# Beta as a row of h in the last stage, and another order of the fused routing, in a ViT mixture-of-experts kernel

**Profile.** The page is one execution under the profiler, slowest core; times in us unless marked ns, Lnnn a source line. Parts: engine busy times, 40 slices in busy tenths (PEclk is TensorE's granted clock), DMA queues, the critical chain, the costliest instruction groups (busy, mean ns, idle before and its releaser), DMA issues. The chain is left out here.

```text
span 3277.9 us, 65460 instructions
## 1 busy us (share of the span) xinstructions
PE 2877.0 (88%) x22516; PEld 1942.0 (59%) x22516; DVE 2206.0 (67%) x4835; ACT 1816.1 (55%) x3711; POOL 1648.2 (50%) x2249
## 2 busy tenths in 40 slices
PE   3999499999999999999999999999833999995999
PEld 3988456656555555555655655555422888885222
DVE  2555567666767676767677777676465888885764
ACT  3555255645454555555555555554434888885653
POOL 0000345537565656565656656565524666664443
PEclk9999699989899998998989999899956999998555
DMA  6664566646464645556466565564354444443983
GB/s 144 169 168 102 72 73 82 82 60 94 74 91 71 90 78 84 79 86 83 80 81 88 80 89 81 78 89 59 62 133 126 131 131 130 132 131 114 266 225 114
DMA packets 328417, 344.38 MB, mean 105 GB/s; under 512 B 46994, under 2 KB 286788, under 8 KB 324516
## 3 DMA queue, kind: packets, MB, share of 16 engines
q1 hardware_dynamic: 297412, 271.67, 47.3%
q0 software_dynamic: 29568, 59.00, 6.3%
q10 hardware_dynamic: 1120, 9.63, 1.0%
HBM read 156.99 MB, written 101.82 MB: 79 GB/s over the span
## 5 line engine op out<-in xcount | busy, mean ns | idle before, releaser
L1375 DVE TENSOR_REDUCE a_mx<-a_sm 128x2 f32<-128x546 f32 x768 | 555.9, 724 | 324.7 <-PE a_sm L953 300.6
L1031 ACT ACTIVATE a_p<-a_st 128x546 f32<-128x546 f32 x768 | 477.2, 621 | 281.2 <-PE a_st L950 271.7
L950 PE MATMUL a_sm<-a_kst,a_qst 96*128 96x273 bf16 x1536 | 381.0, 300 | 114.0 <-DVE a_mx L1375 105.2
L2011 POOL DMA_INDIRECT results_scratch<-x_y,x_rows x304 | 293.8, 967 | 211.3 <-ACT x_y L2102 140.1
L950 PE MATMUL a_st<-a_qst,a_kst 98*128 98x273 bf16 x1536 | 330.4, 299 | 12.2 <-ACT a_p L1031 9.6
L754 POOL TENSOR_SCALAR_AFFINE_SELECT a_p<-a_p 128x508 f32<-128x508 f32 (+1 forms) x384 | 251.0, 681 | 166.2 <-ACT a_p L1031 164.7
L953 PE MATMUL a_sm<-neg_diag,ident_bf 128*128 128x128 bf16 x1536 | 324.0, 230 | 0.0
L950 PEld LDWEIGHTS a_sm<-a_kst,a_qst 96*128 96x128 bf16 x1536 | 155.2, 101 | 263.5 <-DVE a_mx L1375 198.2
L788 POOL DMA_INDIRECT sorted_scratch<-g_x,g_slot_of x264 | 260.5, 987 | 68.8 <-issue 63.2
L832 POOL TENSOR_TENSOR a_parts<-a_qkr,a_parts 96x1092 bf16<-96x1092 f32 x64 | 144.7, 2261 | 264.5 <-DVE a_parts L1174 264.5
L928 PE MATMUL a_work<-a_p,a_vst 128*32 128x273 f32 x3072 | 235.4, 427 | 4.8 <-POOL a_pl L759 4.8
(11 more groups left out here) (307 smaller groups left out, 6834.1 us busy)
## 6 DMA issues: line engine op xcount, KB each, us to landing
a_qst<-a_parts SPq DMA_DIRECT2D x384, 102.4 KB
a_kst<-a_parts SPq DMA_DIRECT2D x384, 102.4 KB
t_pix<-x SPq DMA_DIRECT2D x42, 896.0 KB, 18.8
x_rows<-sorted_scratch SPq DMA_DIRECT2D x76, 416.0 KB, 3.4
f_r<-results_scratch SPq DMA_DIRECT2D x78, 336.0 KB, 8.8
f_h<-mixed_scratch SPq DMA_DIRECT2D x39, 336.0 KB, 6.1
out<-f_y SPq DMA_DIRECT2D x39, 336.0 KB, 3.5
mixed_scratch<-a_hr SPq DMA_DIRECT2D x64, 192.0 KB
```

What stands on the lines that cost most here:

```text
L950: last = pe.matmul(bank[:, t, 0:NT], left[0:rows, h, TILES[t]], right[0:rows, h, 0:NT], start=True, stop=not mask)
L1031: nc.scalar.activation(prob[h // HG][:, h % HG], st[:, :, 0:NT], ACT.Exp).then_inc(exp_done, 1)
L1375: nc.vector.tensor_reduce(mx[:, :, h], sm[:, :, 0:NT], AX.X, ALU.max).then_inc(max_done, 1)
L2011: nc.gpsimd.indirect_dma_start(out=kept["results"][:, :], out_offset=bass.IndirectOffsetOnAxis(ap=rows[b % XB][:, t, E:E + 1].bitcast(I32) ...
```

**Timings so far.**

- median of 3 executions: 3275.75 us (3267.46 to 3281.8)
- the profiled execution: time, span: 3279.65 us, 3277.9 us
- busy share PE, DVE, ACT, POOL: 88%, 67%, 55%, 50%
- mean granted TensorE clock: 0.887
- GB/s in the last three of the page's 40 slices: 266, 225, 114
- transfers of combine (page, part 6): f_r 78, f_h 39, out 39, each 336 KB
- stage attend, by its first and last normalisation: 360.4 to 2252.7 us for 64 images

**Reference program.**

```python
# B = 64 images, 273 tokens each (196 patches + 77 words), E = 192, 12 heads of 16
h = concatenate([tokenize(x), txt], axis=1)
h = h + attention(layernorm(h))              # softmax over 273 keys; patches do not see themselves
x = layernorm(h)                             # 17472 tokens, input of the experts
logits = gelu(x @ w1 + b1) @ w2 + b2         # 8 experts
routing = softmax(logits)
topv, topi = top_k(routing, 2)
gate = topv / (topv.sum() + 1e-8)
moe = sum over the two experts of gate * (gelu(x @ down_w[e] + down_b[e]) @ up_w[e])
out = h + (layer_norm(x + moe) * gamma + beta)
```

**Modification.** In `combine` the buffers of h get a 113th partition that holds beta, and the matrix that they are multiplied by is an identity with a row of ones below it; one matmul does what two did. In `attend` the units `L0`, `L1`, `L2` take the place of `L`; the operations of `choose`, now 40, are dealt out to other heads; `P` comes two heads later; the scatter of the sixth column comes ahead of the third split part.

```diff
-    AT_SHIFTED, AT_EXCLUSIVE, AT_BASE, GATE_OPS = 3, 27, 29, 38
+    AT_SHIFTED, AT_EXCLUSIVE, AT_BASE, GATE_OPS = 5, 29, 31, 40
...
-    ROUTING = [[], ["P", "T0", "T1"], [], [], [], [], [], [], [], ["H0", "H1", "H2"], ["L"], []]
+    ROUTING = [["L2"], ["T0", "T1"], [], ["P"], [], [], [], [], [], ["H0", "H1", "H2"], ["L0"], ["L1"]]
...
-                scatter(st_.s, 2, 2)
+                scatter(st_.s, 2, 3)
                 if st_.core is not None:
                     mask_self(1, st_.core)
-                scatter(st_.s, 4, 1)
+                scatter(st_.s, 5, 1)
                 if st_.front is not None:
                     pool.wait_ge(split, 4 * st_.front[0] + 3)
                     nc.gpsimd.tensor_tensor(parts[:, 2], qk_rest[:], parts[:, 1], ALU.subtract).then_inc(split, 1)
                 if st_.maxima is not None:
                     widen(2, st_.maxima)
-                scatter(st_.s, 5, 1)
...
                 elif kind == "L":
-                    for i in range(G):
-                        pe.wait_ge(work_free[st_.bank(f"H{i}")], st_.turns(f"H{i}") + 1)
-                    for c in range(C):
-                        last = pe.matmul(wb[0:TR, c * NE:(c + 1) * NE], xT[c // TT][:, 0, c % TT * TR:(c % TT + 1) * TR],
-                                         w2_sb[:], start=True, stop=True)
+                    window = Step(WINDOW_STEP[(CHOICE if j == 2 else WINDOW)[st_.s]] + 2)
+                    pe.wait_ge(work_free[window.bank(f"H{j}")], window.turns(f"H{j}") + 1)
+                    for t in range(TT):
+                        last = pe.matmul(wb[0:TR, t * NE:(t + 1) * NE], xT[j][:, 0, t * TR:(t + 1) * TR], w2_sb[:],
+                                         start=True, stop=True)
...
-                    if h == 0 and st_.s in CHOICE:
+                    if h == 2 and st_.s in CHOICE:
                         g = CHOICE[st_.s]
                         act.wait_ge(gate_step, GATE_OPS * g + AT_SHIFTED)
                         nc.scalar.activation(v["routing"][:], v["routing"][:], ACT.Exp).then_inc(ex_ready, 1)
...
-                dve.wait_ge(work_ready, window.seq("L") + 1)
-                tt(over_experts("routing"), lg[0:TR, 0:C * NE].rearrange("p (c e) -> p c e", e=NE),
-                   b2_bc[:].to_broadcast([TR, C, NE]), ALU.add)
-                own()
-                dve.sem_inc(work_free[window.bank("L")], 1)
-                yield
+                for i in range(G):
+                    scored = Step(WINDOW_STEP[g] + (3 if i == 2 else 2))
+                    bank = scored.bank(f"L{i}")
+                    dve.wait_ge(work_ready, scored.seq(f"L{i}") + 1)
+                    tt(over_experts("routing")[:, TT * i:TT * (i + 1), :],
+                       work[bank][0:TR, 0:TT * NE].rearrange("p (c e) -> p c e", e=NE),
+                       b2_bc[:].to_broadcast([TR, TT, NE]), ALU.add)
+                    own()
+                    dve.sem_inc(work_free[bank], 1)
+                    yield
...
                 if s in WINDOW and h >= 10:
-                    advance(WINDOW[s], h - 9)
-                if s in CHOICE and h >= 1:
-                    advance(CHOICE[s], 2)
+                    advance(WINDOW[s], 1)
+                if s in CHOICE:
+                    advance(CHOICE[s], [1, 2, 0, 2, 2, 2, 2, 2, 2, 2, 0, 2][h])
                 if s in PREFIX:
-                    advance(PREFIX[s], 2 if h < 6 else 3)
+                    advance(PREFIX[s], [3, 3, 2, 2, 2, 2, 2, 2, 2, 2, 0, 0][h])
...
-    beta_row = sb("f_beta", [1, 2, E])
-    ones_row = sb("f_ones", [1, TP])
+    add_beta = sb("f_add_beta", [TP + 1, TP])
-    h = [sb(f"f_h{p}", [TP, C, E]) for p in range(HB)]
+    h = [sb(f"f_h{p}", [TP + 1, C, E]) for p in range(HB)]
...
-            sp.dma_start(beta_row[:], beta.rearrange("(a b o) -> a b o", a=1, b=1).to_broadcast([1, 2, E])
-                         ).then_inc(weights_in, 16)
+            for p in range(HB):
+                sp.dma_start(h[p][TP:TP + 1], beta.rearrange("(a b o) -> a b o", a=1, b=1).to_broadcast([1, C, E])
+                             ).then_inc(weights_in, 16)
...
-                    pe.matmul(bank, ident[0:TP, 0:TP], h[g % HB][:, 2 * u:2 * u + 2, :], start=True, stop=False)
-                    pe.matmul(bank, ones_row[:], beta_row[:], start=False, stop=True).then_inc(hb_ready, 1)
+                    pe.matmul(bank, add_beta[:], h[g % HB][:, 2 * u:2 * u + 2, :], start=True, stop=True
+                              ).then_inc(hb_ready, 1)
```

More of the change, by code:

```diff
@@ L579, in has @@
             if unit[0] in "TPHL":
-                return self.s in (TURN if unit[0] == "T" else PREFIX if unit == "P" else WINDOW)
+                return self.s in (TURN if unit[0] == "T" else PREFIX if unit == "P" else CHOICE if unit == "L2" else WINDOW)
             stage = (self.front if unit in FRONT else self.finish if unit in FINISH
@@ L993, in unit @@
                     if n >= G:
-                        act.wait_ge(work_ready, Step(WINDOW_STEP[n // G - 1] + 2).seq("L") + 1)
+                        scored = Step(WINDOW_STEP[n // G - 1] + (3 if n % G == 2 else 2))
+                        act.wait_ge(work_ready, scored.seq(f"L{n % G}") + 1)
                     ins = nc.scalar.copy(xT[n % G][:, j, :], wb[0:96, 0:PIECE])
@@ L1243, in reduce @@
                     done(nc.vector.tensor_reduce(v[o][:], over_experts(name), AX.X, op))
-                window, prefix_at = Step(WINDOW_STEP[g] + 2), Step(WINDOW_STEP[g] + 4)
-                lg, prefix = work[window.bank("L")], work[prefix_at.bank("P")]
-                dve.wait_ge(work_ready, window.seq("L") + 1)
-                tt(over_experts("routing"), lg[0:TR, 0:C * NE].rearrange("p (c e) -> p c e", e=NE),
-                   b2_bc[:].to_broadcast([TR, C, NE]), ALU.add)
-                own()
-                dve.sem_inc(work_free[window.bank("L")], 1)
-                yield
+                prefix_at = Step(WINDOW_STEP[g] + 4)
+                prefix = work[prefix_at.bank("P")]
+                for i in range(G):
[8 more added lines that the diff above has]
+                    yield
                 reduce("lmax", "routing", ALU.max)
@@ L2177, in combine @@
     NG = TOKENS // (N * G)
-    ident = sb_const["ident"]
     def sb(name, shape, dt=F32):
@@ L2230, in load_h @@
                 for i in range(G):
-                    sp.dma_start(h[g % HB][:, T * i:T * (i + 1), :], tiles(src, 0, g, i)).then_inc(h_in[g % HB], 16)
+                    sp.dma_start(h[g % HB][0:TP, T * i:T * (i + 1), :], tiles(src, 0, g, i)).then_inc(h_in[g % HB], 16)
             def load_results(g):
@@ L2269, in _ @@
             nc.gpsimd.memset(minus_half[:], -0.5).then_inc(made, 1)
-            nc.gpsimd.memset(ones_row[:], 1.0).then_inc(made, 1)
+            nc.gpsimd.memset(add_beta[:], 1.0).then_inc(made, 1)
             pool.wait_ge(made, 2)
+            nc.gpsimd.affine_select(out=add_beta[:], in_=add_beta[:], compare_op=ALU.is_ge, fill=0.0, base=-TP,
+                                    pattern=[[0, TP]], channel_multiplier=1).then_inc(made, 1)
+            pool.wait_ge(made, 3)
+            nc.gpsimd.affine_select(out=add_beta[:], in_=add_beta[:], compare_op=ALU.not_equal, fill=1.0, base=0,
+                                    pattern=[[-1, TP]], channel_multiplier=1).then_inc(made, 1)
             def deviation(g):
@@ L2284, in scale @@
                                         ).then_inc(scaled, 1)
-            pool.wait_ge(weights_in, 32)
+            pool.wait_ge(weights_in, 16 * (1 + HB))
             for g in range(NG + 1):
@@ L2294, in _ @@
         def _(pe):
-            pe.wait_ge(weights_in, 32)
-            pe.wait_ge(made, 2)
+            pe.wait_ge(weights_in, 16 * (1 + HB))
+            pe.wait_ge(made, 4)
             for g in range(NG):
@@ L2311, in take_x @@
                     at = slice(C * g + c, C * g + c + 1)
-                    nc.scalar.activation(acc[g % 2][:, c, :], h[g % HB][:, c, :], ACT.Identity,
+                    nc.scalar.activation(acc[g % 2][:, c, :], h[g % HB][0:TP, c, :], ACT.Identity,
                                          bias=kept["shift"][:, at], scale=kept["scale"][:, at]).then_inc(x_ready, 1)
```

**Effect.** Run time went down by 2.4%.

| | median | ratio to the kernel before, 95% interval |
|---|---|---|
| before | 3278.38 us (3267.46 to 3281.8) | |
| changed | 3199.96 us (3196.62 to 3202.92) | 0.9755 [0.9726, 0.9784] |

The forecast was 3233 us, at most 3256 and at least 3212. The change gained 78 us and not 43. The two traces share it out: TensorE's first matmul of `combine` starts 30.8 us earlier (3030.0 against 2999.2 us), and from there to the end of the span it takes 202.0 us instead of 247.9.

A forecast was written before the change was run, and what follows sets the result against it. The prediction took TensorE to bound combine, then a loop and the DMA queues. Net 35 us there plus 8 us in attention gave 3276 - 43 = 3233 us, range 3212 to 3256.

The forecast's parts named there:

- TensorE bounds the last stage, and its second matmul costs as much as the first.: In combine: TensorE busy without a gap from 3031 to 3272 us; matmuls cost 126.5 and 126.1 us, and the second goes.
- Behind it waits a loop of 14.1 us, and transfers at 14.7 to 15.5 us a group; taken as 15.3, 3.3 us less in each of 12 periods, 40 us.: In combine: each group falls from 18.6 to 15.3 us, limited by the shift-to-addition loop and DMA queues; 40 us gained.
- The last group gives 5 us back.: End of combine: normalisation, scaling and additions stand open behind the last shift; 5 us lost, net gain 35 us.
- The attention stage gains 8 us, half of VectorE's idle time in front of the logits.: Attention stage: logits in pieces mostly remove 22.7 us of VectorE idle time, against 7 us of additions; TensorE gains 8 us.
- The moved scatters count as nothing.: Attention stage: moving the scatters was priced at no gain or loss.
- Slower by a scatter in front of the third split part and by prefix operations that crowd the first heads.: Attention stage: delayed spread of q and k costs 1 us an image, 64 us, leaving 3297 us; chance of slower 0.02.

**Why the prediction missed the size.**

The 78 us (64 us on a second chip, 3266.47 to 3202.26) have two causes. About 46 us come from `combine`, where one matmul in place of two takes TensorE out of the way: the stage fell from 247.9 to 202.0 us, and with that edit alone the kernel measured 42.5 and 33.5 us less than the kernel before on two chips, with a last stage of 201.7 and 201.9 us. The other 31 us come from the attention stage, and they are clock: over 58 images, which take 36.8 us less, TensorE idled as long as before (106 us) and spent 171 us instead of 239 at a granted clock of 0.5, 1.2 GHz instead of 2.4. The time was gained in the steps in which the logits are made (412.3 to 390.4 us, 92 to 41 us of them at half clock) and in those behind the first scatters (294.6 to 276.1 us, 27 to 1 us at half clock).

- *TensorE bounds the last stage, and its second matmul costs as much as the first.* Right. The chain that ends last went over to ScalarE, GpSimd and VectorE.
- *Behind it waits a loop of 14.1 us, and transfers at 14.7 to 15.5 us a group; taken as 15.3, 3.3 us less in each of 12 periods, 40 us.* The 40 us came out (212.0 to 171.8 us from the first shift to the last), but by two errors that cancel: the periods before had a mean of 17.7 and not 18.6 us, since the first three were short (13.5, 13.5, 18.0), and those after were 14.3 and not 15.3. The transfers ran at up to 295 GB/s. One steady period in the middle had been taken for all.
- *The last group gives 5 us back.* Wrong in sign. From the last shift to the end took 24.1 us before and 18.9 after. Normalisation and scaling stood behind the last shift before too, and TensorE's last matmuls ended 7.4 us after the scaling; now the additions follow it at once. With 40.2 us between the shifts, 5.2 behind them and 0.5 ahead, `combine` gained 46 us where 35 were forecast.
- *The attention stage gains 8 us, half of VectorE's idle time in front of the logits.* This is the step that failed: 31 us were gained up to the start of `combine`, and not by that wait. Taking the logits a head later, without a wait, changed nothing (3227.05 against 3225.86 us). The forecast priced waits and put the clock at nothing, though the kernel before had a granted clock of 0.93 in this stage, and 68 us less at half clock account for 34 us.
- *The moved scatters count as nothing.* Not in the parts, and in the sum unclear. With the scatters alone put back, the step behind them took 25 us more over all groups and the steps from the choice to the prefix sums 19 us less, as TensorE's stall there was 2.67 instead of 3.43 us in most groups and 25 us less ran at half clock; the kernel took 11 us more than the changed one (3211.10 against 3199.96, on two chips), but with the logits in one block as well it took no more (3201.38 against 3202.26 us).
- *Slower by a scatter in front of the third split part and by prefix operations that crowd the first heads.* It didn't end slower. The scatter's part is there, but far from 1 us in each of 64 images: the 19 us just named. The prefix's part is the reverse: with the new `combine` and the old attention stage, moving the prefix matmuls from head 1 to head 3, with VectorE's part dealt to match, took 27.4 us off by itself (3225.86 to 3198.48). In ten of the eleven groups TensorE stalls 2.6 us at the end of the step of the choice and the clock falls behind that stall. With the prefix matmuls out of the stretch that follows, it came back after a mean of 8.9 instead of 11.6 us, and the steps from the choice to the prefix sums took 340.8 instead of 360.6 us. That this comes near the whole gain outside `combine` is chance: in the changed kernel these steps are no shorter than before (366.0 against 362.4 us), as the moved scatters lengthen them by about as much.

How do the moves add up? Not in the totals. With the logits in one block and the scatters back, the kernel took 3201.38 us beside 3202.26; with the block alone put back 3221.56, with the scatters alone 3211.10. Step by step they repeat over the eleven traces of before, of the changed kernel and of its variants. The steps with the logits took 388.1 to 392.6 us with the logits in pieces (four traces) and 402.0 to 413.2 with one block (seven). The steps from the choice to the prefix sums took 340.8 to 347.2 us with the prefix matmuls in head 3 and the scatters in their old places (three), and 359.7 to 368.8 otherwise (eight). The step behind the first scatters took 276.0 to 276.2 us with the scatters moved (four) and 282.0 to 302.0 otherwise (seven); the same kernel took 302.0 and 284.2 us there on two chips, which is why single totals mislead. What adds up in the whole is this: the length of the 58 images less half of TensorE's time at half clock in them is 1681.2 before, 1678.6 after, and 1678 to 1686 us in all eleven, while the lengths themselves go from 1757 to 1810 us. The Trainium skill, page "TensorE: Matmul & The Clock Gate", Terms, prices throttled time the same way, at half of it for half clock; by that rule 68 us less are 34 us, and the trace agrees with its 36.8.

Three things stay open. The first is whether the prefix matmuls or VectorE's operations in heads 1 and 2, which moved with them, lengthened the low stretch. VectorE's work up to the end of the stall is the same in both traces, and the matmuls lie in the stretch in all 11 groups of one and behind it in all 11 of the other, which speaks for them; neither was moved alone. The second is the size of each move in the total: the same kernel ran its 58 images in 1810.2 and 1785.2 us on two chips. The third is why the clock falls behind the block with TensorE busy.

**What to carry to other kernels.**

Where TensorE is busy over 90% of a stage, read its granted clock step by step before any wait: here a microsecond at half clock cost half a microsecond, and neither the list of waits nor the idle time said so. Look at what follows a block of small matmuls: with 24 passes of 8 columns in one block TensorE spent 64 to 92 us at half clock in the steps that hold it in seven traces, with the same passes in three pieces 27 to 44 us in four, so try to spread them. A matmul with one row of weights cost as much as one with 112; fold it into the other as beta was. Before pricing what takes over from a bound, take all periods and the tail from the trace and not one period in the middle, and judge a placement by more than one run and with its neighbours in place.

**What the runs showed of the hardware.**

- **The clock falls without an idle TensorE.** Behind 24 passes of 8 columns it was 0.50 for 10 us, and TensorE was busy without a gap in the 16 us before the fall and the 4 us behind it (1117 to 1137 us of before). In none of the nine steps of before in which the clock fell behind the logits had TensorE idled more than 0.12 us at a time in the 14 us ahead. In `combine` before, it stayed at 0.50 through 240 us of unbroken work; after, with TensorE idle more than half the time, it was 0.71. Two windows of after:

```profile
3020.00:3060.00 40.00, 18.74 (x36) 8.97 (x36) 33.33 (x79) 28.16 (x64) 19.48 (x10) 0.71 1.00 295
3060.00:3100.00 40.00, 18.17 (x36) 8.70 (x36) 32.64 (x95) 28.98 (x66) 22.00 (x9) 0.70 1.02 285
```

- **A tiny VectorE operation can take as long as GpSimd's.** `g_x<-g_top,g_rkept`, 4 elements per partition, took 2.18 us while GpSimd's `a_parts` subtraction ran, and the two that followed 0.38 us each. Timeline of before:

```profile
1163.86 2.25 POOL L832 TENSOR_TENSOR a_parts<-a_qkr,a_parts 96x1092 bf16<-96x1092 f32 x1 [4.16 <-DVE a_parts L1174]
...
1163.95 2.18 DVE L1239 TENSOR_TENSOR g_x<-g_top,g_rkept 112x4 f32<-112x4 f32 x1
...
1166.69 0.76 DVE L1239 TENSOR_TENSOR g_x<-g_top,g_rkept 112x4 f32<-112x4 f32 x2
...
1166.82 0.29 PE L950 MATMUL a_sm<-a_kst,a_qst 96*128 96x273 bf16 x1 [2.57 <-DVE a_mx L1375]
```

  The maxima stand behind it in VectorE's list, and TensorE behind them. The Trainium skill, page "SBUF — State Buffer", section "Who interferes with whom", has a VectorE operation with two inputs in SBUF contend with a GpSimd one that reads SBUF, and the later one wait. The trace agrees. It shows besides that the wait can outlast the first GpSimd instruction: 2.95 us where more of them followed without a gap, 2.17 us where the issue of a DMA came after the second. The first group of the kernel before, which has nothing to scatter yet, bears it out: 2.94 us there and 2.18 us in the other ten.
- **fp32 passes followed each other faster with one matrix of weights than with two in turn.** At the same clock of 0.50, `combine`'s passes of 384 columns started every 0.775 us before (identity and ones in turn, 1.55 us for the two passes of a matmul) and every 0.64 us after, except for 0.775 us behind each stall. The weights were loaded for each pass in both. The two kernels also differ in the rows of the weights (112 and 1 against 113), and no run here parts the two.
